# Banks of head sums, a joint GpSimd power and the order of a software-pipelined mLSTM cell

### What is the reference?

```python
C = qk * D_mat
normalizer = jnp.maximum(jnp.abs(C.sum(axis=-1, keepdims=True)), jnp.exp(-max_log_D))
h = jnp.einsum('hst,htd->hsd', C / (normalizer + EPS), vh)        # EPS = 1e-6
h = h.transpose(1, 0, 2).reshape(Slen, D)
h = (h - h.mean(-1)) / jnp.sqrt(h.var(-1) + LN_EPS) * ln_scale     # LN_EPS = 1e-5
...
x = x + jnp.tanh(g_xattn[0]) * h
x = x + jnp.tanh(g_ffn[0]) * ffn(_layernorm(x))                    # router, 8 experts, top 2
```

### What was edited?

- The 8 normalisers of batch n, the variance of the head output of batch n-1 and the mean square of batch n-3 lie side by side in one tile. GpSimd adds their epsilons in one instruction and raises all 10 columns to -1 or -1/2 in a second one. The reciprocal on VectorE and the two separate one-column powers go; VectorE's order is now `den`, `center`, `den2`, product of scores, `scale` (which waits for the joint power), `residual`, statistics.
- Head sums alternate between banks 6 and 7; turned rows and logits move to bank 1, beside the exponents of the late keys.
- TensorE's step begins with exponents and scores; the turned rows come between two halves of the head sums. ScalarE's step begins with the exponential.
- The early values (`v_low`) of the first three pairs of batches are loaded before the gate parts are stored, on semaphores of their own.
- After the last batch, the filler matmuls write bank 0 instead of 5.

```diff
-            def head_rstd(b):                       # 128x1 add, 128x1 power
-            def row_rstd(b):                        # 128x1 scale and add, 128x1 power, 128x1 product
+            def powers(n):
+                k = n % 2
+                if n == 0:
+                    pool.wait_ge(pw_c, 5)
+                if live(n, B):
+                    pool.wait_ge(den_done, n + 1)
+                if live(n - 1, B):
+                    pool.wait_ge(h_stat, n)
+                if live(n - 3, B):
+                    pool.wait_ge(sq_done, n - 2)
+                nc.gpsimd.tensor_tensor(pw_sum[:, k], pw_in[:, k, 1:PV], pw_eps[:], ALU.add).then_inc(pw_added, 1)
+                pool.wait_ge(pw_added, n + 1)
+                nc.gpsimd.tensor_tensor(pw[:, k], pw_sum[:, k], pw_exp[:], ALU.pow).then_inc(pw_done, 1)
...
             for b in range(STEPS):                  # GpSimd
+                if live(b - HEAD_LAG, B + 3):
+                    powers(b - HEAD_LAG)
                 if live(b - NORM_LAG, B):
-                    row_rstd(b - NORM_LAG)
+                    row_bias(b - NORM_LAG)
                 if live(b - RES_LAG, B):
                     row_mean(b - RES_LAG)
-                if live(b - HEAD_LAG, B):
-                    head_rstd(b - HEAD_LAG)
...
             for b in range(STEPS):                  # ScalarE
+                if live(b, B):
+                    decays(b)
                 if live(b - ROUTE_LAG, B):
                     copy_xnT(b - ROUTE_LAG)
-                if live(b, B):
-                    decays(b)
+                if live(b - SQ_LAG, B):
+                    squares(b - SQ_LAG)
...
             for b in range(STEPS):                  # TensorE
-                if live(b - ROUTE_LAG, B):
-                    turn_xn(b - ROUTE_LAG)
                 if live(b, B):
                     exponents(b)
                     scores(b)
+                if live(b - SUMS_LAG, B):
+                    head_sums(b - SUMS_LAG, 0)
+                if live(b - ROUTE_LAG, B):
+                    turn_xn(b - ROUTE_LAG)
+                if live(b - SUMS_LAG, B):
+                    head_sums(b - SUMS_LAG, 1)
...
-                if live(b - SUMS_LAG, B):
-                    head_sums(b - SUMS_LAG)
...
             def head_den2(b):                       # VectorE
-                nc.vector.scalar_tensor_tensor(out=den2[:, k].unsqueeze(2), in0=hp(b)[:, :, DH:DH + 1], scalar=NORM_EPS,
-                                               in1=den[:, k].unsqueeze(2), op0=ALU.add, op1=ALU.max).then_inc(p1_seq, 1)
-            def head_rden(b):
-                nc.vector.reciprocal(rden[:, k], den2[:, k]).then_inc(p1_seq, 1)
+                nc.vector.tensor_tensor(pw_in[:, k, 2:2 + HEADS].unsqueeze(2), hp(b)[:, :, DH:DH + 1], den[:, k].unsqueeze(2),
+                                        ALU.max).then_inc(den_done, 1)
             def head_scale(b):
-                dve.wait_ge(p1_seq, 4 * b + 3)
+                dve.wait_ge(pw_done, b + 1)
...
             def residual(b):
-                dve.wait_ge(h_rs, b + 1)
+                dve.wait_ge(pw_done, b + 2)
...
             for b in range(STEPS):                  # VectorE
                 ...
                     head_den2(b - HEAD_LAG)
-                    head_rden(b - HEAD_LAG)
-                    head_scale(b - HEAD_LAG)
                 if live(b, B):
                     weigh(b)
...
+                if live(b - HEAD_LAG, B):
+                    head_scale(b - HEAD_LAG)
                 if live(b - RES_LAG, B):
                     residual(b - RES_LAG)
...
         def sums_bank(b):
-            return 6 if b < B - 1 else 0
+            return 6 + b % 2
```

More of the change, by code:

```diff
@@ L149, in flamingo_block @@
         cT = sb("cT", [P, 2, CW], stack=cell)
+        PV = 2 + HEADS + 1
         den = sb("den", [P, 2, HEADS], stack=cell)
-        den2 = sb("den2", [P, 2, HEADS], stack=cell)
-        rden = sb("rden", [P, 2, HEADS], stack=cell)
+        pw_in = sb("pw_in", [P, 2, PV], stack=cell)
+        pw_eps = sb("pw_eps", [P, PV - 1], stack=cell)
+        pw_exp = sb("pw_exp", [P, PV - 1], stack=cell)
+        pw_sum = sb("pw_sum", [P, 2, PV - 1], stack=cell)
+        pw = sb("pw", [P, 2, PV - 1], stack=cell)
         hn = sb("hn", [P, 2, HEADS, DH], stack=cell)
         h_st = sb("h_st", [P, 2, 6], stack=cell)
-        h_mv = sb("h_mv", [P, 2, 2], stack=cell)
-        h_var = sb("h_var", [P, 2, 1], stack=cell)
-        h_rstd = sb("h_rstd", [P, 2, 1], stack=cell)
         h_sc = sb("h_sc", [P, 2, D], stack=cell)
@@ L161, in flamingo_block @@
         x_sq = sb("x_sq", [P, 2, D], stack=cell)
-        x_ss = sb("x_ss", [P, 2, 1], stack=cell)
-        x_var = sb("x_var", [P, 2, 1], stack=cell)
-        x_rstd = sb("x_rstd", [P, 2, 1], stack=cell)
         x_bias = sb("x_bias", [P, 2, 1], stack=cell)
@@ L243, in flamingo_block @@
         lhs_c = sem("lhs_c")
+        pw_c = sem("pw_c")
         rt_c = sem("rt_c")
@@ L277, in flamingo_block @@
         z_ld = [sem("z_ld0"), sem("z_ld1")]
+        low_ld = [sem("low_ld0"), sem("low_ld1"), sem("low_ld2")]
         z_ps = sem("z_ps")
@@ L283, in flamingo_block @@
         p1_seq = sem("p1_seq")
+        den_done = sem("den_done")
         hn_done = sem("hn_done")
         h_stat = sem("h_stat")
-        h_pool = sem("h_pool")
-        h_rs = sem("h_rs")
         hsc_done = sem("hsc_done")
@@ L291, in flamingo_block @@
         sq_done = sem("sq_done")
-        x_pool = sem("x_pool")
+        den_seq = sem("den_seq")
+        pw_added = sem("pw_added")
+        pw_done = sem("pw_done")
         x_rs = sem("x_rs")
@@ L350, in flamingo_block @@
         STEPS = B + LOGIT_LAG
+        ROOT = int(D ** 0.5)
+        assert ROOT * ROOT == D
         def later(step, n):
@@ L363, in sums_bank, with turn_place, pw_step @@
         def sums_bank(b):
-            return 6 if b < B - 1 else 0
-        def turn_bank(b):
-            return 7 if b < B - GB else b - (B - GB) + 1
+            return 6 + b % 2
+        def turn_place(b):
+            return (1, 2 * S) if b < B - GB else (2 + b - (B - GB), 0)
+        def pw_step(b):
+            return b + 1
         def split_batch(b):
@@ L443, in load_z, with load_low @@
                                  m_dram[:, t, 0, j:j + 2, r, hs].rearrange("q j h s -> q j (h s)")).then_inc(z_ld[k], 16)
+            def load_low(p):
                 if 2 * p >= LOW:
@@ L448, in load_z @@
                     sp.dma_start(lows[c * SH:(c + 1) * SH, 2 * p % LOW:2 * p % LOW + 2, c],
-                                 ctx_in[2 * p:2 * p + 2, 0:SH, c * P:(c + 1) * P].rearrange("b p d -> p b d")).then_inc(z_ld[k], 16)
+                                 ctx_in[2 * p:2 * p + 2, 0:SH, c * P:(c + 1) * P].rearrange("b p d -> p b d")).then_inc(low_ld[p % 3], 16)
             def pair_rows(rows, p):
@@ L464, in _ @@
             sp.wait_ge(rhs_copied, 3)
+            for p in range(LOW // 2):
+                load_low(p)
             store_parts(0)
@@ L470, in _ @@
                     load_z(p)
+                if LOW // 2 <= p < B // 2:
+                    load_low(p)
                 if p == 1:
@@ L511, in _ @@
             nc.gpsimd.memset(neg_half[:], -0.5).then_inc(rt_c, 1)
+            nc.gpsimd.memset(pw_exp[:], -0.5).then_inc(pw_c, 1)
+            nc.gpsimd.memset(pw_eps[:], LN_EPS).then_inc(pw_c, 1)
+            nc.gpsimd.memset(pw_in[:], 1.0).then_inc(pw_c, 1)
+            pool.wait_ge(pw_c, 2)
+            nc.gpsimd.memset(pw_exp[:, 1:1 + HEADS], -1.0).then_inc(pw_c, 1)
+            nc.gpsimd.memset(pw_eps[:, 1:1 + HEADS], NORM_EPS).then_inc(pw_c, 1)
             nc.gpsimd.memset(z_rhs[:, 0], 0.0).then_inc(rt_c, 1)
@@ L579, in route_constants @@
                 nc.gpsimd.tensor_copy(dump[:], dump_i[:].rearrange("p e j -> p (e j)")).then_inc(rt_p, 1)
-            def head_rstd(b):
[L582 to L586, removed]
+            def powers(n):
[11 more added lines that the diff above has]
+                nc.gpsimd.tensor_tensor(pw[:, k], pw_sum[:, k], pw_exp[:], ALU.pow).then_inc(pw_done, 1)
@@ L588, in row_mean @@
             def row_mean(b):
                 pool.wait_ge(x1_done, b + 1)
-                nc.gpsimd.tensor_scalar(x_nm[:, b % 4], x_sum[:, b % 2], -1.0 / D, None, ALU.mult).then_inc(nm_done, 1)
-            def row_rstd(b):
[L593 to L599, removed]
+                nc.gpsimd.tensor_scalar(x_nm[:, b % 4], x_sum[:, b % 2], -1.0 / (D * ROOT), None, ALU.mult).then_inc(nm_done, 1)
@@ L601, in _, with row_bias @@
+            def row_bias(b):
+                pool.wait_ge(pw_done, b + 4)
+                nc.gpsimd.tensor_scalar(x_bias[:, b % 2], x_nm[:, b % 4], pw[:, (b + 3) % 2, 1 + HEADS:2 + HEADS], float(ROOT),
+                                        ALU.mult, ALU.mult).then_inc(x_rs, 1)
             for b in range(STEPS):
+                if live(b - HEAD_LAG, B + 3):
+                    powers(b - HEAD_LAG)
                 if live(b - NORM_LAG, B):
```

(90 more changed lines are left out.)

2 lines of the change are left out of this document (1 added, 1 removed).

### What did one profiled run look like?

How to read it: one execution, slowest core, us unless ns; L and a number is a source line. 1 busy time by engine, 2 the same in 40 slices (tenths; PEclk the granted TensorE clock), 3 DMA queues, 4 the chain that set the end, 5 groups by cost and what they waited for, 6 DMA issues and landing times.

```text
span 613.7 us, 15566 instructions
## 1 busy us (share of the span) xinstructions
PE 531.0 (87%) x6053; PEld 460.4 (75%) x6053; DVE 382.3 (62%) x846; ACT 279.7 (46%) x495; POOL 299.8 (49%) x422
## 2 busy tenths in 40 slices
PE   7987678878643268999999999999999999999992
PEld 6874566666413146989989989889889889899892
DVE  5945989989749636853853853853853764764610
ACT  3663567666535524542542542632632632632410
POOL 7601566565625672073464563563554554541244
PEclk9997999999995678999999999999999999999997
DMA  8902133334720135036236236236226336320233
GB/s 269 352 23 42 53 93 101 98 121 125 264 70 1 17 88 179 4 59 167 53 52 172 53 46 179 52 43 180 53 34 182 59 34 181 61 34 4 32 35 35
DMA packets 55558, 56.80 MB, mean 93 GB/s; under 512 B 12896, under 2 KB 51264, under 8 KB 55376
## 3 DMA queue, kind: packets, MB, share of 16 engines
q1 hardware_dynamic: 43216, 39.00, 20.1%
q0 software_dynamic: 12288, 17.05, 17.3%
HBM read 37.68 MB, written 18.35 MB: 91 GB/s over the span
## 4 chain that ended last, share of the span: by engine, by line
PE 71%; DVE 7%; POOL 7%; ACT 6%; issue 5%; DMA 2%; SPq 1%; ACTq 0%; DVEq 0%; POOLq 0%
PE ps L1115 10%; PE ps L1113 10%; PE ps L1114 10%; PE ps L1097 10%; PE ps L1099 10%; PE ps L1098 10%; PE ps L1082 2%; ACT xn L763 2%; PE ps L921 2%; ACT decay L747 2%; PE ps L893 1%; PE ps L1013 1%; POOL x_rstd L597 1%; PE ps L904 1%; POOL xg L654 1%
## 5 line engine op out<-in xcount | busy, mean ns | idle before, releaser
L666 POOL DMA_INDIRECT out_dram<-y_w,s_ix x64 | 103.5, 1618 | 162.0 <-ACT y_w L850 150.0
L1113 PE MATMUL ps<-w2h,hh 128*128 128x256 f32 x512 | 145.2, 284 | 0.0
L1115 PE MATMUL ps<-w2h,hl 128*128 128x256 f32 x512 | 144.1, 281 | 0.0
L1114 PE MATMUL ps<-w2l,hh 128*128 128x256 f32 x512 | 144.0, 281 | 0.0
L840 ACT ACTIVATE hf<-ps,b_cols 128x512 f32<-128x512 f32 x128 | 88.1, 689 | 81.3 <-PE ps L1099 80.4
L1097 PE MATMUL ps<-xh,w1h 128*128 128x512 f32 x256 | 101.8, 398 | 2.9 <-DVE xl L1523 2.9
L1098 PE MATMUL ps<-xl,w1h 128*128 128x512 f32 x256 | 101.6, 397 | 0.0
L1099 PE MATMUL ps<-xh,w1l 128*128 128x512 f32 x256 | 101.6, 397 | 0.0
L1114 PEld LDWEIGHTS ps<-w2l,hh 128*128 128x128 f32 x512 | 96.4, 188 | 0.0
L1113 PEld LDWEIGHTS ps<-w2h,hh 128*128 128x128 f32 x512 | 96.4, 188 | 0.0
L1115 PEld LDWEIGHTS ps<-w2h,hl 128*128 128x128 f32 x512 | 96.4, 188 | 0.0
(11 more groups left out here) (196 smaller groups left out, 853.0 us busy)
## 6 DMA issues: line engine op xcount, KB each, us to landing
w_raw<-in_L_ffn_w_dram SPq DMA_DIRECT2D x16, 1024.0 KB, 7.3
x_all<-in_x_dram SPq DMA_DIRECT2D x8, 512.0 KB, 8.2
c_all<-in_ctx_dram SPq DMA_DIRECT2D x8, 512.0 KB, 8.6
xn_scratch<-xn SPq DMA_DIRECT2D x16, 256.0 KB, 2.4
out_dram<-x_all SPq DMA_DIRECT2D x8, 512.0 KB, 3.8
v_low<-in_ctx_dram SPq DMA_DIRECT2D x32, 64.0 KB
out_dram<-zero_tile SPq DMA_DIRECT2D x1, 1024.0 KB, 10.7
b_all<-in_L_ffn_b_dram SPq DMA_DIRECT2D x1, 1024.0 KB, 6.3
```

Of the source, the lines that this page charges most:

```text
L666: nc.gpsimd.indirect_dma_start(out, bass.IndirectOffsetOnAxis(ap=s_ix[:, k, j:j + 1], axis=0), y_w[:, k, j], None, compute_op=ALU.add).the ...
L1113: nc.tensor.matmul(o, hh[:, k, m, js], w2h[:, wk, m], start=(m == 0), stop=False)
L1114: nc.tensor.matmul(o, hh[:, k, m, js], w2l[:, wk, m], start=False, stop=False)
L1115: last = nc.tensor.matmul(o, hl[:, k, m, js], w2h[:, wk, m], start=False, stop=(m == HC - 1))
```

### What were the times without the change?

| | |
|---|---|
| time, median of 3 (lowest to highest) | 615.85 us (615.47 to 616.28) |
| profiled execution: its time, its span | 615.61 us, 613.7 us |
| PE, DVE, ACT, POOL busy | 531.0 (87%), 382.3 (62%), 279.7 (46%), 299.8 (49%) us |
| first and last product of scores and decay start at | 54.6 and 159.3 us |
| in 90 to 100 us of the span: PE, DVE, ACT, POOL busy | 8.15, 9.46, 6.69, 6.06 us |

### What did the forecast say?

The prediction took a loop of about 4.5 us a step through VectorE and GpSimd's wide power as the bound; 33 us for steps and 4 for the last, less 0.7, gave 652 us. It predicted 650 us, range 627 to 658.

### Did it help?

Change in run time: +5.5%.

| | before | after |
|---|---|---|
| time, median of 4 each | 615.93 us (615.47 to 616.28) | 649.33 us (648.26 to 650.28) |
| profiled execution: its time, its span | 615.61 us, 613.7 us | 650.28 us, 648.5 us |
| first, last product of scores and decay | 54.6, 159.3 us | 53.1, 184.4 us |
| mean step between them | 3.38 us | 4.24 us |
| end of the cell (first maximum of the router's logits) | 176.5 us | 211.4 us |

The ratio is 1.0552, with a 95% interval of 1.053 to 1.0573: the kernel is slower by 33 us. All of it lies in the cell, whose end moves by 34.9 us in the traces; routing and experts take what they took.

What follows compares the result with a forecast made beforehand.

Steps and rivals of the forecast that it cites:

- The power's price: GpSimd's joint power: one column 0.59 us, four 1.06 us, so ten about 2.0 us, straight on from those two.
- The loop's length: Loop from den2 through GpSimd's power and head_scale to the next den2: about 4.5 us, 1.1 above now.
- GpSimd's part: On GpSimd: add with hand-over 0.30 us, power 2.0, two more hand-overs under 0.1 each; about 2.45 us.
- VectorE's part: On VectorE: head_scale, then residual to den2, then den2 itself; 2.05 us of the loop.
- the three terms named: On VectorE: head_scale 0.42 us, residual to den2 1.51 from start to start, den2 itself 0.15.
- The sum by stretches: Cell's steps 33 us more, last steps about 4 more, start 0.7 back; 615.9 + 36 = 652 us.
- The steps: Some 30 steps of the cell, each with a loop 1.1 us longer: 33 us more.
- The last steps: After the last batch has entered the cell: two full loops and three wide powers, about 4 us more.
- The start: Start of the kernel: earlier values and a shorter queue of loads give back 0.7 us.
- The named way to the other side: Wide GpSimd power at one column's 0.6 us: loop 3.1 us, time about 606 us; faster by over 0.2% had chance 0.07.
- The easing of the other loops: Reciprocal leaves VectorE, about 0.2 us, and exponents no longer stand behind turned rows in the ScalarE and TensorE loop.

### Why was the prediction right?

- **Main cause, shown.** The reciprocal of the 8 normalisers left VectorE, where it took 0.20 us, for a GpSimd power of ten columns that takes 1.98 us. `head_scale` waits for the power, and the next batch's `den2`, on which the next power waits, stands behind `head_scale` in VectorE's queue. A step is this loop, 4.36 us. With the reciprocal alone put back on VectorE the kernel took 602.63 us, 14 us less than the kernel before; with a multiply in the power's place (the reciprocals and roots left out), 602.6 us. With the same power, but both queues reordered so that less stands between one power and the next, it took 633.37 us. The change's other parts are a gain, and this one loses some 47 us.
- **The power's price** was drawn straight through one column (0.585 us) and four (1.058 us): about 2.0 us for ten. Measured: 1.98 us, and 0.725 us and 1.65 us in kernels with powers of two and of eight columns. It is close to a straight line of 0.155 us a column. By the Trainium skill, "GPSIMD Engine Reference", section 3.1, an ordinary two-input operation takes about 2.6 cycles an element on a GpSimd core. An estimate from that page, at the 1.2 GHz of its section 1, is 0.02 us for nine further columns. The multiply agrees, since ten columns take 0.207 us and the one-column product of the kernel before takes 0.22 us; the power does not go by that figure.
- **The loop's length** was put at 4.5 us: GpSimd's part 2.45, VectorE's 2.05. Measured from the add on, GpSimd's part is 2.30 us (101.56 to `head_scale` at 103.86 in the trace) and VectorE's, with the handover to the add, 2.06. GpSimd's part holds less handover than was counted: 0.28 us from the add to the power, and 0.04 us from the power's end to `head_scale`. In VectorE's part the three terms named, 0.42, 1.51 and 0.15, add up to 2.08; the first is too long, since the residual starts 0.34 us after `head_scale`, and the 0.09 us from `den2` to the add makes up for it.
- **The sum by stretches** missed in three terms that cancelled. The steps were to cost 33 us and cost 26.6 (from 104.7 to 131.3 us between the first and the last product): the loop is 0.14 us shorter than forecast, and the first three steps, before it has closed, average 3.0 us. The last steps were to cost about 4 us and cost 9.8 (from 17.2 to 27.0 us between the last product and the router's maximum). The start was to give back 0.7 us and gave 1.5. Together the traces show 34.9 us against 36. The sum gave 652 us, the forecast was 650, and 649.3 was measured. The mechanism was right, but that the total came so near is in part luck: one term was 6.4 us too large and another 5.8 us too small.
- **The term priced too low** is that of the last steps: two full loops and three wide powers were counted, and they are there. At the forecast's own prices, 1.1 us for a loop and 1.4 us for a power that is wide and not narrow, they would come to 6.4 us and not 4. And a step without a product of scores took 2.26 us before, not 3.38, and 4.36 us after, so that the two loops cost 4.2 us together. The first of them starts later too: the division by the normalisers of the third last batch came ahead of the last product before and now waits behind it for a power, 1.9 us (from the last product to the division of the second last batch it takes 2.80 us before and 6.83 after, of which 2.1 us are the first loop). The three wide powers cost 2.1 us and not 4.2; the last two are paid for a single column each. These are 8.2 us of the 9.8.
- **The clock** adds the remaining 1.6 us, which the forecast did not have. From the last normalised rows to the router's maximum it takes 5.3 us against 3.7. TensorE is at 1.2 GHz there: the last transposes, the router's matmuls and four filler matmuls took 3.60 us in the chain of waits, and 2.07 us before at 2.4 GHz.
- **The named way to the other side**, a wide power at the price of one column, would have ended at about 606 us. The power was not cheap, but the estimate of what a cheap one brings was near the mark, as the multiply shows.
- **The easing of the other loops** was named and is real, but hidden: with the reciprocal on VectorE the step is 3.07 us against 3.38.

GpSimd's queue keeps its order even where a later instruction has its inputs first. With `den2` moved ahead of `head_scale` but the row mean left in its place, the add had its inputs 0.96 us before it started, and the kernel stayed at 650.67 us. Only when the row mean was moved too did the loop shrink, to 3.78 us, and the time to 633.37 us. The Trainium skill, "Perfetto Trace Analysis", section "Tensor Engine Instruction (MATMUL, LD_WEIGHTS)", counts VectorE, ScalarE and GpSimd as strict first-in, first-out; these traces agree, with the 0.96 us that the add stood ready.

### What carries over to other kernels?

Before work is moved to an engine with idle time, close the loop: if the engine that gives the work away waits for the result in the same step, the duration itself counts, not the idle share of the engine that takes it, and only what the first engine has to do meanwhile hides it (here 0.95 us of the 2.55 from `den2` to `head_scale`). Price a wide version of a narrow instruction by two widths from the trace; here a column of a power is 0.155 us, and eight of them replace one reciprocal of 0.20 us. When a loop is cut by reordering one queue, look for a second way round through the other engine's queue. And price the last steps by themselves: work that hid one wait in a full step is missing there.

### What did the runs show of the hardware?

- A GpSimd power over 128 partitions took 0.585, 0.725, 1.058, 1.65 and 1.98 us for 1, 2, 4, 8 and 10 columns, while a ten-column multiply took 0.21 us and a ten-column add 0.21 us (0.31 us in the kernel with both queues reordered).
- The ten-column power took 1.98 us in the changed kernel, where VectorE was busy 83.7 of 131.3 us between the first and the last product, and 2.10 us where the same power came round sooner and VectorE was busy 91.1 of 116.1 us. The row mean took 0.40 us where it fell beside VectorE's centring of the head output (113.68 to 114.16 us), and 0.22 us in the changed kernel, where it fell beside the statistics. What stretches them was not tried.
- TensorE's granted clock between the last product and the cell's end was 0.58 in the changed kernel and 1.00 before. It was still 1.00 from 184 to 188 us, where TensorE was busy 1.65 of 4.00 us, and 0.50 from 190 us on; why it fell in this kernel and not in the one before was not tried. The same matmuls take 1.5 us more of the chain of waits at 1.2 GHz than at 2.4 GHz.
